# Cross-attention: four consecutive heads per unit in 64 rows, units taken in pairs, four masked key variants

### Which function is being tuned?

```python
def _L1_xattn_ref(query, key, value, mask, W_Q, W_K, W_V, W_O):
    D_MODEL, NUM_HEADS = 256, 16
    D_K = D_MODEL // NUM_HEADS                      # 16
    Q = _split_heads(jnp.einsum('bsd,ed->bse', query, W_Q))
    K = _split_heads(jnp.einsum('bsd,ed->bse', key, W_K))
    V = _split_heads(jnp.einsum('bsd,ed->bse', value, W_V))
    scores = jnp.einsum('bhqd,bhkd->bhqk', Q, K) / jnp.sqrt(jnp.float32(D_K))
    scores = jnp.where(mask[:, None, :, :], -jnp.inf, scores)
    attn = jax.nn.softmax(scores, axis=-1)
    attn = jnp.where(jnp.isnan(attn), 0.0, attn)
    out = jnp.einsum('bhqk,bhkd->bhqd', attn, V)
    ...
    return jnp.einsum('bsd,ed->bse', out, W_O)

x = x + _L0_attn_ref(...)                           # stage l0a
x = x + _L0_xattn_ref(ctx_1024, ctx_1024, _layernorm(x, axis=-1), ...)   # stage l0x
x = x + _L0_ffn_ref(...)                            # stage l0f
x = x + _L1_attn_ref(...)                           # stage l1a
x = x + _L1_xattn_ref(_layernorm(x, axis=-1), ctx_1024, ctx_1024, ...)   # stage l1x
x = x + _L1_ffn_ref(...)
```

### What was edited?

In cross-attention a unit `u` of a window now takes the heads `4u` to `4u+3`, which lie in 64 consecutive rows of `qT`: rows 0 to 63 for even units, 64 to 127 for odd ones. The keys have four masked variants instead of eight, each serving one head of the upper and one of the lower half. Units are taken in pairs: `score_pair` issues the masks of both, and then products over 64 rows and two heads each, alternating between the halves; `weigh` takes the values of both units, in eight products. `probsT` has four buffers instead of two. A new loop, `paired_body`, sets TensorE's order, with the transposes of `s-4` ahead of the scores of `s` and `s+1`, those of `s-3` behind them, and the values of `s-6` and `s-5`. VectorE inverts the sums of two units at once, after the maxima of the next unit, and copies of outputs and the residual come two steps later.

```diff
     def unit_heads(u):
 
         if cross:
-            return [(lanes * (u // 2) + 2 * n + u % 2, u // 2, 0) for n in range(UH)]
+            return [(UH * u + n, u // 2, 64 * (u % 2)) for n in range(UH)]
         return [(UH * u + 2 * c + r, 2 * u + c, dh * r) for r in range(2) for c in range(2)]
...
+    turned_held = 4 if cross else 2
+    late = 2 if cross else 0
...
-        kT = sb("kT", [P, qc, lanes, G, keys] if cross else [P, qc, G, keys])
+        kT = sb("kT", [P, qc, UH, G, keys] if cross else [P, qc, G, keys])
...
-                if cross:
-
-                    h, c, _ = heads_here[0]
-                    nc.tensor.matmul(bank[:], core.ident16[:], mask_neg[:, b:b + 1, :].broadcast_to([P, UH, P]), start=True, stop=False)
-                    nc.tensor.matmul(bank[:], qT[:, c, b * P:(b + 1) * P], kT[:, c, u % 2:lanes:2, b, :], start=False, stop=True).then_inc(score_full, 1)
-                    return
                 if memory:
                     for n in (0, 2):
                         nc.tensor.matmul(bank[:, n:n + 2, 0:keys], core.ident16[:], w["causal"][:].unsqueeze(1).broadcast_to([P, 2, keys]),
@@ -506,6 +505,20 @@
                                           start=rotary, stop=rotary or n % 2 == 1)
                 mm.then_inc(score_full, 1)
 
+            def score_pair(g, s):
+
+                b, u = divmod(s, per_window)
+                scores(g, s)
+                scores(g, s + 1)
+                for n in (0, 2):
+                    for half in range(2):
+                        _, c, row = unit_heads(u + half)[n]
+                        rows = slice(row, row + 64)
+                        mm = nc.tensor.matmul(score[(s + half) % ring][:, n:n + 2, :], qT[rows, c, b * P:(b + 1) * P], kT[rows, c, n:n + 2, b, :],
+                                              start=False, stop=(n == 2))
+                        if n:
+                            mm.then_inc(score_full, 1)
+
...
-                pe.wait_ge(probsT_ready, g * units + s + 1)
+                pe.wait_ge(probsT_ready, g * units + s + (2 if cross else 1))
                 bank = free(pe, tag, g) if nth == 0 else pv[pv_turns.bank(tag)]
                 if cross:
-                    c, odd = divmod(u, 2)
-                    for n, (h, _, _) in enumerate(unit_heads(u)):
-                        mm = nc.tensor.matmul(bank[32 * n:32 * n + 32, c * P:(c + 1) * P], v[:, b, h // 2, 2 * odd:2 * odd + 2, :].rearrange("p a e -> p (a e)"),
-                                              probsT[:, s % 2, n, :], start=(odd == 0), stop=(odd == 1))
+
+                    nth += 1
+                    c = u // 2
+                    for odd in range(2):
+                        for n in range(4):
+                            mm = nc.tensor.matmul(bank[32 * n:32 * n + 32, c * P:(c + 1) * P], v[:, b, 4 * c + n, 2 * odd:2 * odd + 2, :].rearrange("p a e -> p (a e)"),
+                                                  probsT[:, (s + n // 2) % turned_held, 2 * (n % 2) + odd, :], start=(odd == 0), stop=(odd == 1))
...
+            def paired_body(g, more):
+                for s in range(0, units + 6, 2):
+                    if 0 <= s - 4 < units:
+                        turn_probs(g, s - 4)
+                    if s < units:
+                        score_pair(g, s)
+                    if more and s == units + 2:
+                        queries(g + 1)
+                    if 0 <= s - 3 < units:
+                        turn_probs(g, s - 3)
+                    if s >= 6:
+                        weigh(g, s - 6)
+                    if more and s == units:
+                        transposes(g + 1)
+                    if more and s == units + 4:
+                        keys_of(g + 1)
+                    if window_at(s, 7) is not None:
+                        out_project(g, window_at(s, 7))
+                if more:
+                    values(g + 1, range(G // 2))
+                out_project(g, G - 1)
+                if more:
+                    values(g + 1, range(G // 2, G))
+
             def body(g, more):
+                if cross:
+                    return paired_body(g, more)
...
-                    for n in range(lanes):
+                    for n in range(UH):
                         cp = nc.scalar.activation(kT[:, c, n, :, :], src, ACT.Copy, scale=w["lane"][:, n:n + 1])
...
-                    if part_at(s, 4) is not None:
-                        copy_outputs(g, *part_at(s, 4))
+                    if part_at(s, 4 + late) is not None:
+                        copy_outputs(g, *part_at(s, 4 + late))
...
-            def invert_sums(g, s):
+                nc.vector.tensor_copy(probsT[:, s % turned_held, :, :], pT[:]).then_inc(probsT_ready, 1)
+
+            def invert_sums(g, s, n=1):
                 b = s // per_window
-                dve.wait_ge(probs_ready, (g * units + s + 1) * UH)
-                if s >= held:
-                    dve.wait_ge(normed, g * units + s - held + 1)
+                dve.wait_ge(probs_ready, (g * units + s + n) * UH)
+                if s + n - 1 >= held:
+                    dve.wait_ge(normed, g * units + s + n - held)
+                at = slice(s % held, s % held + n)
                 if cross and pair_mask:
-                    nc.vector.reciprocal(rsum[:, s % held, :], rsum[:, s % held, :]).then_inc(recip_ready, 1)
-                    dve.wait_ge(recip_ready, g * units + s + 1)
-                    nc.vector.tensor_scalar(rinv[:, s % held, :], rsum[:, s % held, :], keep[:, b:b + 1], None, ALU.mult).then_inc(rinv_ready, 1)
+                    nc.vector.reciprocal(rsum[:, at, :], rsum[:, at, :]).then_inc(recip_ready, n)
+                    dve.wait_ge(recip_ready, g * units + s + n)
+                    nc.vector.tensor_scalar(rinv[:, at, :], rsum[:, at, :], keep[:, b:b + 1], None, ALU.mult).then_inc(rinv_ready, n)
                     return
-                nc.vector.reciprocal(rinv[:, s % held, :], rsum[:, s % held, :]).then_inc(rinv_ready, 1)
+                nc.vector.reciprocal(rinv[:, at, :], rsum[:, at, :]).then_inc(rinv_ready, n)
...
-                    if window_at(s, 6) is not None:
-                        residual(g, window_at(s, 6))
+                    if window_at(s, 6 + late) is not None:
+                        residual(g, window_at(s, 6 + late))
                     if more and s == units - 2:
                         normalise_windows(g + 1)
-                    if 1 <= s <= units:
+                    if cross and 2 <= s <= units and s % 2 == 0:
+                        invert_sums(g, s - 2, 2)
+                    if not cross and 1 <= s <= units:
                         invert_sums(g, s - 1)
...
-    c["lane"] = (row[:, None] // 16 == np.arange(8)[None, :]).astype(np.float32)
+    c["lane"] = (row[:, None] // 16 % UH == np.arange(UH)[None, :]).astype(np.float32)
```

More of the change, by code:

```diff
@@ L227, in attention_block @@
         qT = sb("qT", [P, qc, TOK])
-        kT = sb("kT", [P, qc, lanes, G, keys] if cross else [P, qc, G, keys])
+        kT = sb("kT", [P, qc, UH, G, keys] if cross else [P, qc, G, keys])
         v = sb("v", [P, G, heads // 2, 4, dh] if cross else [P, G, heads, dh])
         probs = sb("probs", [P, held, UH, keys])
-        probsT = sb("probsT", [P, 2, UH, P])
+        probsT = sb("probsT", [P, turned_held, UH, P])
         negmax = sb("negmax", [P, held, UH])
@@ L490, in scores @@
                     pe.wait_ge(probs_ready, (g * units + s - ring + 1) * UH)
+                if cross:
+                    nc.tensor.matmul(bank[:], core.ident16[:], mask_neg[:, b:b + 1, :].broadcast_to([P, UH, P]), start=True, stop=False)
+                    return
                 heads_here = unit_heads(u)
-                if cross:
-                    h, c, _ = heads_here[0]
-                    nc.tensor.matmul(bank[:], core.ident16[:], mask_neg[:, b:b + 1, :].broadcast_to([P, UH, P]), start=True, stop=False)
-                    nc.tensor.matmul(bank[:], qT[:, c, b * P:(b + 1) * P], kT[:, c, u % 2:lanes:2, b, :], start=False, stop=True).then_inc(score_full, 1)
-                    return
                 if memory:
@@ L547, in weigh @@
                         h, _, row = unit_heads(u)[n]
-                        mm = nc.tensor.matmul(bank[row:row + dh, cols[n % 2]], v[:, b, h, :], probsT[:, s % 2, n, :],
+                        mm = nc.tensor.matmul(bank[row:row + dh, cols[n % 2]], v[:, b, h, :], probsT[:, s % turned_held, n, :],
                                               start=True, stop=True)
@@ L657, in body @@
             def body(g, more):
-                for s in range(units + 4):
+                for s in range(units + 4 + late):
                     if s < units:
@@ L786, in copy_probs @@
                 dve.wait_ge(pT_full, g * units + s + 1)
-                nc.vector.tensor_copy(probsT[:, s % 2, :, :], pT[:]).then_inc(probsT_ready, 1)
-            def invert_sums(g, s):
```

(19 more changed lines are left out.)

### What does the profiler show before the change?

The page is one execution under the profiler, slowest core; times in us unless marked ns, Lnnn a source line. Parts: engine busy times, 40 slices in busy tenths (PEclk is TensorE's granted clock), DMA queues, the critical chain, the costliest instruction groups (busy, mean ns, idle before and its releaser), DMA issues. The chain is left out here.

```text
span 2929.7 us, 53328 instructions
## 1 busy us (share of the span) xinstructions
PE 2594.6 (89%) x17322; PEld 1893.6 (65%) x17323; DVE 1551.6 (53%) x3325; ACT 1258.8 (43%) x4594; POOL 865.3 (30%) x862
## 2 busy tenths in 40 slices
PE   5989878898988997999999999888988958999998
PEld 3555554454447885667776777644444427999998
DVE  5565656666664333454455445557767774333332
ACT  3343435656653222433243333446656643333332
POOL 2343432433332220221122112232322302333333
PEclk8989889999999998999999999989999977999999
DMA  4000000000000001000000000040000034777775
GB/s 170 0 0 0 0 12 22 11 11 21 11 1 1 0 0 33 1 0 0 0 0 0 0 0 0 4 150 16 8 8 16 0 119 142 198 197 198 197 198 146
DMA packets 75389, 138.50 MB, mean 47 GB/s; under 512 B 18656, under 2 KB 49120, under 8 KB 74816
## 3 DMA queue, kind: packets, MB, share of 16 engines
q1 hardware_dynamic: 59520, 110.42, 11.3%
q0 software_dynamic: 15808, 27.30, 5.0%
HBM read 119.74 MB, written 17.96 MB: 47 GB/s over the span
## 5 line engine op out<-in xcount | busy, mean ns | idle before, releaser
L648 ACT ACTIVATE l1a_probs<-l1a_score,l1a_negmax 128x144 f32<-128x144 f32 x512 | 187.1, 383 | 336.0 <-DVE l1a_negmax L783 336.0
L1529 PE MATMUL tile_h<-tile_rowsT,x_res 128*128 128x128 f32 x2272 | 266.4, 276 | 1.3 <-DVE tile_rowsT L1577 1.3
L1529 PEld LDWEIGHTS tile_h<-tile_rowsT,x_res 128*128 128x128 f32 x2272 | 260.9, 193 | 1.9 <-issue 1.9
L400 POOL TENSOR_TENSOR l1x_probs<-l1x_probs,l1x_rinv 128x512 f32<-128x512 f32 x128 | 133.1, 1040 | 301.6 <-DVE l1x_rinv L797 301.6
L1566 ACT ACTIVATE tile_hid_high<-tile_h 128x512 fp32r<-128x512 f32 x142 | 84.8, 597 | 319.3 <-PE tile_h L1529 319.3
L648 ACT ACTIVATE l1x_probs<-l1x_score,l1x_negmax 128x128 f32<-128x128 f32 x512 | 180.5, 375 | 93.2 <-DVE l1x_negmax L783 93.2
L648 ACT ACTIVATE l0x_probs<-l0x_score,l0x_negmax 128x128 f32<-128x128 f32 x512 | 180.5, 375 | 90.2 <-DVE l0x_negmax L783 90.0
L398 POOL TENSOR_TENSOR l1a_mem_probs<-l1a_probs,l1a_rinv 128x64 f32<-128x64 f32 x128 | 37.4, 292 | 612.2 <-DVE l1a_rinv L799 612.0
L400 POOL TENSOR_TENSOR l0x_probs<-l0x_probs,l0x_rinv 128x512 f32<-128x512 f32 x128 | 132.4, 1039 | 280.1 <-DVE l0x_rinv L799 280.1
L1496 POOL DMA_INDIRECT out<-tile_res,moe_put x71 | 113.0, 1592 | 270.6 <-DVE tile_res L1597 267.7
L1542 PE MATMUL tile_y<-moe_w_high,tile_hid_high 128*128 x568 | 166.2, 293 | 0.0
(11 more groups left out here) (314 smaller groups left out, 7041.1 us busy)
## 6 DMA issues: line engine op xcount, KB each, us to landing
x_res<-in_moe_w SPq DMA_DIRECT2D x71, 1024.0 KB, 5.2
moe_w<-in_moe_w POOLq DMA_DIRECT2D x8, 1024.0 KB, 18.1
l0x_ctx<-in_ctx SPq DMA_DIRECT2D x8, 512.0 KB, 3.9
l1x_ctx<-in_ctx SPq DMA_DIRECT2D x8, 512.0 KB, 4.0
out<-x_res SPq DMA_DIRECT2D x1, 4096.0 KB, 13.7
moe_table<-route_xn SPq DMA_DIRECT2D x1, 4096.0 KB, 15.5
x_res<-in_x SPq DMA_DIRECT2D x1, 3584.0 KB, 16.4
l0x_mask_words<-in_key_mask SPq DMA_DIRECT2D x8, 256.0 KB, 4.1
```

Source lines behind the costliest of these rows:

```text
L400: nc.gpsimd.tensor_tensor(own, own, by.broadcast_to([P, UH, P]), ALU.mult).then_inc(normed, 1)
L648: nc.scalar.activation(probs[:, s % held, n, :], score[s % ring][:, n, 0:keys], ACT.Exp, bias=negmax[:, s % held, n:n + 1], accum_out=rsum ...
L1529: mm = nc.tensor.matmul(h_ps[half][:, f * P:(f + 1) * P], w1[:, k % 2, c, at:at + P], rowsT[:, k % 2, c, :], start=(c == 0), stop=(c == DC ...
```

### How fast was the old version?

| | |
|---|---|
| median of 3 runs | 2937.31 us (2933.57 to 2941.28) |
| the profiled execution | 2931.5 us, span 2929.7 us |
| busy over the span | PE 2594.6 us (89%), DVE 1551.6 (53%), ACT 1258.8 (43%), POOL 865.3 (30%) |
| mean granted TensorE clock | 0.961 |
| score products of l0x and of l1x | 130.7 and 130.9 us of PE busy |
| masked key copies of l0x on VectorE | 40.9 us in 61 copies, mean 744 ns |

### Did it help?

Change in run time: +0.78%.

The kernel after takes 2959.09 us (median of 5 runs, 2955.12 to 2968.87) against 2937.31 us for the kernel before on the same chip (5 runs): a ratio of 1.0078 with a 95% interval of 1.0062 to 1.0094. It is slower, by 22 us; 2888 us was forecast.

A forecast was written before the change was run, and what follows sets the result against it. TensorE was taken to pace the cross-attention stages, then a loop through VectorE and GpSimd at 4.1 us per pair. 8 x (4.0 + 2.5) = 52 us saved gave 2885 us; 3 us for the clock made 2888 us, range 2850 to 2935.

The forecast's parts named there:

- products over 64 rows overlap: Cross-attention scores on TensorE: products over 64 rows overlap in twos, a pair's scores costing about 0.9 us instead of 1.7 us.
- The closed loop: Cross-attention pairs: inversion, scaling and transposes precede the next two scores; 4.1 us per pair against 4.75, second stage 0.25 more.
- 4.0 and 2.5 us saved per group: Savings per group in first and second cross-attention, from six pairs in the loop; eight groups give 52 us, 2885 us.
- The hole there: New hole at each group's start: about 3.6 us of waiting for two units' exponentials and GpSimd.
- half the key copies against the longer drain: Per group, four key copies of 0.74 us on VectorE go; draining two more units at the end returns about that.
- The likeliest case is a drop that is rare or brief; I charge 3 us: TensorE's clock behind the hole at each group's start: a rare or brief drop, 3 us charged, giving 2888 us.
- tail risk: Clock falling at every group's start and staying down over several pairs, 2965 us; slower overall was given 0.13.
- The other side named, 2965 us: Clock falls at every group's start over several pairs: 5 us more per group where 3.3 were won; slower, chance 0.13.

### Why was the prediction wrong?

**The outcome and its cause.** The kernel went from 2937.31 to 2959.09 us. The main cause is the one part of the change that is on VectorE: it inverts the sums of two units together, and only after the maxima of the next unit. With that part alone undone and all of the pairing kept, the kernel took 2893.16 us, 1.5% less than before; with that part alone put into the kernel before, it took 2983.26 us, 1.5% more. It delays work in two places. At each group's start TensorE waits 3.53 us instead of 2.05 us for the first transposes. Behind that, each pair of score products is tied to the chain over VectorE and GpSimd. The second cost is the clock, which falls behind such waits. With the waits of a group's start filled by products that nobody reads, the changed kernel took 2919.66 us, 39 us less. With one unit's sums inverted at a time and its waits filled it took 2863.08 us, 30 us less than with them open. So of the 66 us that the double inversion costs, 57 us remain when the clock is held in nearly all groups, and only about 9 us are a greater loss by the clock. Most of the clock's loss came with the paired order, whichever way the sums were inverted.

**That products over 64 rows overlap was right.** Two units' scores over 64 rows were to run side by side. The four score products take 1.07 us where 1.72 us stood before; 0.9 us was assumed, so the gain was put somewhat too high. The Trainium skill, "TensorE: Matmul & The Clock Gate", section "Packing small matmuls — row/col tiling", says that products in different row groups run side by side in the array; the trace agrees, 1024 columns of four float32 products in 1.07 us against 0.86 us for 512 columns at full height.

**The closed loop was right.** The next two scores were to come only after the inversion, scaling and transposes of the units before. This loop was put at 4.1 us per pair in the first cross-attention and about 4.35 us in the second; the trace shows 4.16 and 4.50 us, ended by a wait of TensorE for GpSimd's scaling (0.84 and 1.18 us) except where an output projection fills it. When one unit's sums were inverted at a time, the loop opened: a pair without a projection took 3.65 us, one with a projection 4.15 us.

**"4.0 and 2.5 us saved per group" was wrong, even at full clock.** The groups that kept the full clock took 52.7 us (from 54.44) and 54.5 us (from 54.77): 1.7 and 0.3 us saved, 16 us in all where 52 us were forecast. They are groups with filler in the first wait, which did not move the work behind it. The sum multiplied the gain of a steady pair by six and left two terms out. In the first cross-attention at full clock the parts of a group are:

| part of a group | before | new order, full clock |
|---|---|---|
| first mask to the masks of unit 4 | 5.4 us | 7.3 us |
| from there to the end of the last scores | 27.8 us | 23.0 us |
| end of the last scores to the next group | 21.3 us | 22.4 us |

The middle gained 4.8 us, more than the 4.0 us forecast. The start lost 1.9 us: the hole there, TensorE's new wait for the first transposes, was named with its size, about 3.6 us, but its length was not put into the sum, only the clock behind it. The end was put at nothing, half the key copies against the longer drain, and lost 1.1 us. The wait of 1.15 us for the key copies did go, but the longer lag moved one of two output projections (0.97 us) and the transposes of one more unit behind the last scores. In the second cross-attention the same three parts give 3.4 us won in the middle, and 2.0 and 1.2 us lost at the start and the end.

**"The likeliest case is a drop that is rare or brief; I charge 3 us" was wrong too.** The drop came in every measured group. In one group of the first cross-attention the granted clock was 0.60 over the 11.8 us behind the hole and 1.00 in the steady part that followed, and over a group it was 0.91 to 0.97 in the first and 0.88 to 0.94 in the second cross-attention, where the kernel before had 0.99 to 1.00. The drop costs 2.1 and 2.8 us per group (54.8 against 52.7 us, 57.3 against 54.5 us), 39 us in all, not 3 us. Filling the waits gave the same size: the two cross-attentions became 31 us shorter, and the falls that remained cost some 6 us more. This step and the one above were each off by 36 us, and it took both to turn the sign: 2937 - 16 + 3 and 2937 - 52 + 39 are both 2924 us, faster than before. The trace of before had shown the fall at the same kind of place: in its first self-attention the products right behind a wait of 3.14 us still ran at a granted clock of 1.00, those behind the next wait, of 1.93 us, at 0.50. That was read as a tail risk and was the normal case. The Trainium skill, "TensorE: Matmul & The Clock Gate", section "HAM oscillation — how this bites in real kernels", describes the same form, there with waits for DMA: a wait in each turn of a loop returns the engine to its low level, and the burst behind each wait starts slow. The trace agrees for most groups: each has a first wait of 3.5 to 3.9 us and a mean clock below 1.00, but in two of eight groups of the first cross-attention the clock held behind that wait of 3.53 us and fell only behind the next two, of 1.16 and 0.87 us.

**The other side named, 2965 us, was near the result, but not by its own numbers.** It had the clock fall at every group's start and stay down over several pairs, which is what happened. But it took 5 us per group for the clock, from a gain of 3.3 us per group. The clock cost 2.5 us in the mean and the gain at full clock was 1.0 us; the two errors cancelled, so that it came within 6 us is luck.

**What stays open.** Part of the clock's cost is not tied to the first hole. With that one alone filled, the clock fell behind two later waits of 1.16 and 0.88 us in four of seven groups of the first cross-attention, at the group's end in a fifth, and held in two with the same order of work. With all three waits of the start filled it still fell in three of seven, behind the unfilled waits of 1.08 and 0.96 us at the group's end. Only with one unit's sums inverted at a time, and a wait at the end filled too, did it hold in all. Why one group falls and its twin does not is not shown. Nor was it tried to shorten the group's end, or to fill it with the double inversion kept.

### What carries over to other kernels?

When a change batches a small operation on one engine, ask what starts later at the first turn and which loop it joins: joining two reciprocals into one of 0.2 us cost 57 to 66 us here. Write the start and the end of a group into the sum beside the steady part; a gain per step times the number of steps leaves both out. And where the trace before shows TensorE at half speed behind waits in one stage, give a new wait of that size in another stage a price in the sum, here 2 to 3 us per group in the mean, beside the length of the wait itself.

### What did the runs show of the hardware?

The clock falls behind quite short waits, and not always. A wait of 2.05 us at the group's start was enough in five of eight groups of the first cross-attention when the changed kernel inverted one unit's sums at a time (masks of 1.06 instead of 0.59 us), while in the changed kernel as it stands the clock held behind 3.53 us in two of eight. The kernel before, with 0.43 and 1.58 us at nearly the same place, kept 1.00 in all seven groups of its first cross-attention. Behind a wait of 1.93 us, groups of the kernel before, with only the inversion of two units' sums together put in, went both ways: 56.6 us at a clock of 1.00, and 58.7 us at 0.94.

A fall need not cost time. In two groups of that kernel the products behind the 1.93 us ran at half speed, the next wait shrank from 1.58 us to 0.23 and 0.37 us, and the group took only 0.15 to 0.2 us longer (56.7 and 56.8 us at a mean clock of 0.97).

Work that nobody reads can pay: 2048 columns of float32 products per group ahead of the first transposes, 3.6 us of TensorE, made the kernel 23 us faster, since they stand where the engine waits and keep its clock.
